# One-row bias products in the gated layer, fewer groups with the maximum subtracted on VectorE, new orders

## What was changed

The biases of gate and value come in as one row each instead of 128 equal rows. GpSimd multiplies the rows by the reciprocal of the weight scale (rows). For each sequence TensorE transposes the column of activation scales to one row (rT), which ScalarE copies out, and starts each of the four banks with a float32 product of that row and 512 columns of the bias row (GB); the bf16 products of GV are added on top. ScalarE takes the silu straight from the bank, with its scale, and one VectorE instruction scales the value bank and multiplies it by the gate. SHIFTED loses self attention and keeps groups 1 and 5 of eight in each cross attention. The orders of all four engines are new; of the warm steps in the last layer 21 products are left of 39.

```diff
-SHIFTED = {0: (1, 3), 1: (1, 3, 5, 7), 4: (1, 3, 5, 7)}
+SHIFTED = {1: (1, 5), 4: (1, 5)}
...
     "PE": (
-        "... i.y j.S3 j.PV2 j.PT4 j.PO0 j.PT5 j.PV3 j.PT6 j.PV4 j.PV5 j.PT7 j.PV6 k.xqT j.PO1 j.PV7 j.PO2 "
-        "k.GV0 k.GV1 k.GV2 j.oT0 k.warm3 j.y k.GV3 k.warm15 l.xqT k.warm2 l.GV0 l.GV1 l.GV2 l.GV3 k.warm4 k.hT0 "
-        "k.warm9 k.hT1 k.y l.warm5 l.hT0 l.hT1 l.warm1 l.y"),
+        "... j.PT2 j.PT3 i.y j.S3 j.PV2 j.PT4 j.PO0 j.PT5 j.PV3 j.PV4 j.PT6 j.PV5 j.PT7 j.PO1 k.rT j.PV6 j.PV7 k.GB3 "
+        "j.PO2 k.GB1 k.GB0 j.oT0 k.GB2 k.xqT j.y k.GV0 k.GV1 k.GV2 k.GV3 k.warm7 l.rT k.warm1 l.xqT l.GB0 l.GB2 "
+        "l.GB1 l.GV0 l.GV1 l.GV2 l.GB3 l.GV3 k.warm5 k.hT0 k.hT1 l.warm1 k.y l.warm4 l.hT0 l.warm1 l.hT1 l.warm1 "
+        "l.y"),
     "ACT": (
-        "... j.PT7 k.xqT j.ov2 k.gate0 j.oT0 k.gate1 l.xqT k.round0 k.round1 "
-        "l.gate0 k.hT0 l.gate1 k.hT1 l.round0 l.round1 l.hT0 l.hT1"),
+        "... j.PT7 k.rT j.ov2 j.oT0 k.xqT k.gate0 k.gate1 l.rT l.xqT l.gate0 l.gate1 k.round0 k.round1 k.hT0 k.hT1 "
+        "l.round0 l.round1 l.hT0 l.hT1"),
     "DVE": (
-        "... i.xn j.M7 k.quant0 k.quant1 j.o0 k.quant2 k.quant3 i.ternary8 j.rec1 j.rec2 j.o1 j.o2 k.gate0 k.value0 "
-        "k.gate1 k.hidden0 j.y j.stats j.aggr j.var k.value1 j.xn l.quant0 k.hidden1 l.quant1 l.quant2 l.quant3 "
-        "k.hscale0 k.hscale1 l.gate0 l.gate1 k.round0 l.value0 l.value1 l.hidden0 l.hidden1 k.round1 l.hscale0 "
-        "l.hscale1 k.y k.stats l.round0 k.aggr l.round1 k.var k.xn l.y l.stats l.aggr l.var l.xn"),
+        "... j.rec2 j.o2 i.ternary8 j.y j.stats j.aggr j.var k.hidden0 j.xn l.quant0 l.quant1 l.quant2 l.quant3 "
+        "k.hidden1 k.hscale0 k.hscale1 l.hidden0 l.hidden1 k.round0 k.round1 l.hscale0 l.hscale1 k.y l.round0 "
+        "l.round1 k.stats k.aggr k.var k.xn l.y l.stats l.aggr l.var l.xn"),
...
+                def rT_step(s, ph=ph):
+                    pe.wait_ge(sem["quant"], ph.at("quant", s, 3))
...
+                    pe.transpose(front[0:1, 2 * T:3 * T], q1[:, s, 3:4], ident[:, :]).then_inc(sem["r_ps"], 1)
...
+                def GB(s, r, ph=ph):
+                    e, q = r // 2, r % 2
+                    pe.wait_ge(rows_scaled, 2)
+                    pe.wait_ge(sem["r_sb"], ph.at("r_sb", s))
+                    if s == 0:
+                        pe.wait_ge(sem["pT_sb"], cross1.at("pT_sb", NB - 1))
+                    else:
+                        name = "h_ready" if e else "silu"
+                        pe.wait_ge(sem[name], ph.at(name, s - 1, q))
+                    pe.matmul(bank[r][:, :], inv_scale[0:1, s, :], bit_rows[e][:, q * 512:(q + 1) * 512],
+                              start=True, stop=False)
...
                 def GV(s, r, ph=ph):
...
-                                       start=(c == 0), stop=(c == DC - 1))
+                                       start=False, stop=(c == DC - 1))
...
                 def gate(s, q, ph=ph):
-                    act.wait_ge(sem["gpre"], ph.at("gpre", s, q))
-                    nc.scalar.activation(g_act[s][:, q * 512:(q + 1) * 512], g_pre[s][:, q * 512:(q + 1) * 512],
-                                         ACT.Silu).then_inc(sem["silu"], 1)
+                    act.wait_ge(sem["quant"], ph.at("quant", s, 6))
+                    act.wait_ge(sem["gv_ps"], ph.at("gv_ps", s, q))
+                    nc.scalar.activation(g_act[s][:, q * 512:(q + 1) * 512], bank[q][:, :], ACT.Silu,
+                                         scale=q1[:, s, 4:5]).then_inc(sem["silu"], 1)
...
-                def gate(s, q, ph=ph):
...
-                    V.scalar_tensor_tensor(out=g_pre[s][:, cols], in0=bank[q][:, :], scalar=q1[:, s, 4:5],
-                                           in1=w["bit_bg"][:, cols], op0=ALU.mult, op1=ALU.add).then_inc(sem["gpre"], 1)
-
-                def value(s, q, ph=ph):
...
-                    V.scalar_tensor_tensor(out=val[s][:, cols], in0=bank[2 + q][:, :], scalar=q1[:, s, 5:6],
-                                           in1=w["bit_bv"][:, cols], op0=ALU.mult, op1=ALU.add).then_inc(sem["val"], 1)
-
                 def hidden(s, q, ph=ph):
...
-                    V.tensor_tensor(hid[s][:, cols], g_act[s][:, cols], val[s][:, cols],
-                                    ALU.mult).then_inc(sem["h_ready"], 1)
+                    V.scalar_tensor_tensor(out=hid[s][:, cols], in0=bank[2 + q][:, :], scalar=q1[:, s, 5:6],
+                                           in1=g_act[s][:, cols], op0=ALU.mult, op1=ALU.mult).then_inc(sem["h_ready"], 1)
...
+                def scale_rows(s, e, ph=ph):
...
+                    P.tensor_tensor(bit_rows[e], bit_rows[e], gamma[0:1, 1, e:e + 1].to_broadcast([1, F]),
+                                    ALU.mult).then_inc(rows_scaled, 1)
```

More of the change, by code:

```diff
@@ L86 @@
     "PE": (
[15 rows of a table removed]
-    "ACT": (
[13 rows of a table removed]
-    "DVE": (
[6 rows of a table removed]
-        "e.var f.zT e.xn f.W0 g.down g.norm f.W1 f.D0 g.Q0 g.Q1 f.A f.D1 g.R0 g.Q2 f.y f.stats f.aggr f.var g.Q3 "
[8 rows of a table removed]
-        "l.hscale1 k.y k.stats l.round0 k.aggr l.round1 k.var k.xn l.y l.stats l.aggr l.var l.xn"),
[15 rows of a table added]
+        "l.y"),
+    "ACT": (
[14 rows of a table added]
+    "DVE": (
[14 rows of a table added]
+        "l.round1 k.stats k.aggr k.var k.xn l.y l.stats l.aggr l.var l.xn"),
     "POOL": (
[L134 to L137, removed]
+        "a.K0 a.v b.v a.K1 b.K0 b.K1 c.kx c.K0 c.K1 c.K2 a.var c.q c.qT d.kx c.K3 b.var d.qT d.K0 d.K1 d.q d.K2 "
+        "d.K3 c.var e.xT d.var e.D0 e.D1 e.var g.down g.norm f.xT g.Q0 f.D0 f.D1 g.Q1 g.Q2 g.vl f.var g.Q3 h.down "
+        "h.norm h.Q0 h.vl h.Q1 h.Q2 h.Q3 i.kx g.var i.q i.K0 i.K1 i.K2 j.kx i.K3 i.qT j.K0 h.var j.qT j.q j.K1 "
+        "k.rows0 j.K2 j.K3 k.rows1 i.var k.residual j.var l.residual k.var l.var"),
 }
@@ L192, in build_decoder @@
         if ph.kind == "bit":
-            ph.signals(quant=8, xqT_ps=1, xqT_sb=1, gv_ps=4, gpre=2, silu=2, val=2, h_ready=2, hquant=5,
+            ph.signals(quant=8, xqT_ps=1, xqT_sb=1, gv_ps=4, silu=2, h_ready=2, r_ps=1, r_sb=1, hquant=5,
                        h_round=2, hq_ready=2, hT_ps=2, hT_sb=2)
@@ L329, in build_decoder @@
         g_act = [kd[s][:, F:2 * F] for s in range(NB)]
-        val = [kd[s][:, 2 * F:3 * F] for s in range(NB)]
         hid = [kd[s][:, 3 * F:4 * F] for s in range(NB)]
@@ L350, in build_decoder @@
             w[name] = raw[:, 2 * F * i:2 * F * (i + 1)]
-        w["bit_bg"] = w_vo[:, 0:4, :].rearrange("p h c -> p (h c)")
-        w["bit_bv"] = w_vo[:, 4:8, :].rearrange("p h c -> p (h c)")
+        w["bit_bg"] = w_vo[0:1, 0:4, :].rearrange("p h c -> p (h c)")
+        w["bit_bv"] = w_vo[0:1, 4:8, :].rearrange("p h c -> p (h c)")
+        bit_rows = (w["bit_bg"], w["bit_bv"])
+        inv_scale = sb("inv_scale", [1, NB, T])
         sem = {name: ctx.enter_context(nc.semaphore(name)) for name in totals}
@@ L368, in build_decoder @@
         filled, zeroed = semaphore("filled"), semaphore("zeroed")
+        rows_scaled = semaphore("rows_scaled")
         tables, angles, table_sin = semaphore("tables"), semaphore("angles"), semaphore("table_sin")
@@ L749, in Y @@
                                   start=(f == 0), stop=False)
+                def rT_step(s, ph=ph):
+                    pe.wait_ge(sem["quant"], ph.at("quant", s, 3))
+                    for read in front_read(ph, s):
+                        pe.wait_ge(*read)
+                    pe.transpose(front[0:1, 2 * T:3 * T], q1[:, s, 3:4], ident[:, :]).then_inc(sem["r_ps"], 1)
                 def xqT_step(s, ph=ph):
                     pe.wait_ge(sem["quant"], ph.at("quant", s, 5))
-                    for read in front_read(ph, s):
-                        pe.wait_ge(*read)
+                    pe.wait_ge(sem["r_sb"], ph.at("r_sb", s))
                     fb = front[:, :].bitcast(BF16)
@@ L765, in GV @@
                         pe.wait_ge(wsum, WSUM_STEPS)
[L767 to L771, removed]
                     for c in range(DC):
@@ L794, in _ @@
                     "ru": ru, "zT": zT_step, "spread": spread_step, "H": H, "D": Dl, "A": A_step, "Y": Y,
-                    "xqT": xqT_step, "GV": GV, "hT": hT_step}
+                    "rT": rT_step, "xqT": xqT_step, "GB": GB, "GV": GV, "hT": hT_step}
             walk("PE", phases, steps)
@@ L929, in hidden, with rT_step @@
                                          bank[q][:, :], ACT.Gelu_apprx_tanh).then_inc(sem["h1" if k else "h0"], 1)
+                def rT_step(s, ph=ph):
+                    act.wait_ge(sem["r_ps"], ph.at("r_ps", s))
+                    nc.scalar.copy(inv_scale[0:1, s, :], front[0:1, 2 * T:3 * T]).then_inc(sem["r_sb"], 1)
                 def xqT_step(s, ph=ph):
@@ L956, in _ @@
                     "wabs": weight_abs, "H": lambda s, q, f=hidden: f(s, 0, q), "D": lambda s, q, f=hidden: f(s, 1, q),
-                    "xqT": xqT_step, "gate": gate, "round": round_step, "hT": hT_step}
```

(37 more changed lines are left out.)

## The program it belongs to

```python
# self attention of layer 0 (16 heads, causal) and both cross attentions (32 heads)
attn = softmax(scores, axis=-1)
# the last feed-forward layer
def bit_linear(x, w, b):
    gamma_x = clip(max(abs(x), axis=-1, keepdims=True), 1e-05, None)
    scale_x = 127.0 / gamma_x
    x_dq = clip(round(x * scale_x), -128.0, 127.0) / scale_x
    gamma_w = clip(mean(abs(w)), 1e-05, None)
    w_dq = clip(round(w / gamma_w), -1.0, 1.0) * gamma_w
    return einsum('bsd,hd->bsh', x_dq, w_dq) + b
gate = silu(bit_linear(x, gate_w, gate_b))     # 256 -> 1024
val = bit_linear(x, val_w, val_b)              # 256 -> 1024
return bit_linear(gate * val, out_w, out_b)    # 1024 -> 256
```

## Where the time went without the edit

| | |
|---|---|
| time, median of 3 | 211.82 us (211.81 to 211.9) |
| profiled execution, its time | 210.67 us |
| its span, slowest core | 208.8 us (cores: 207.6 to 208.8) |
| granted TensorE clock, by core | 0.994 to 1.000 |
| busy, PE / DVE / ACT / POOL | 189.8 / 148.6 / 124.6 / 63.3 us |
| chain that ended last | PE 67%, DVE 16%, issue 6%, ACT 4%, DMA 3%, POOL 2% |

### One profiled run, no edit

How to read it: one execution, slowest core, us unless ns; L and a number is a source line. 1 busy time by engine, 2 the same in 40 slices (tenths; PEclk the granted TensorE clock), 3 DMA queues, 4 the chain that set the end, 5 groups by cost and what they waited for, 6 DMA issues and landing times.

```text
span 208.8 us, 4218 instructions; the slowest of 8 cores (207.6 to 208.8 us)
## 1 busy us (share of the span) xinstructions
PE 189.8 (91%) x1459; PEld 139.3 (67%) x1468; DVE 148.6 (71%) x392; ACT 124.6 (60%) x305; POOL 63.3 (30%) x91
## 2 busy tenths in 40 slices
PE   8699989999999999799969897999999999988981
PEld 8455554477755689588858797797876645457760
DVE  0098477683486926872777979896698769999983
ACT  2047776687788936415688483645384979870550
POOL 6031373337102003401427524404706270201021
PEclk9999999999999999999999999999999999999999
DMA  3979999960050059500000000000006300000001
GB/s 58 278 179 298 323 314 258 276 181 3 9 191 5 2 143 279 185 0 3 0 0 0 0 3 2 3 0 2 0 3 120 106 3 0 2 5 0 0 3 50
DMA packets 9365, 17.17 MB, mean 82 GB/s; under 512 B 4256, under 2 KB 6560, under 8 KB 8320
## 3 DMA queue, kind: packets, MB, share of 16 engines
q1 hardware_dynamic: 9344, 16.90, 28.6%
HBM read 16.63 MB, written 0.26 MB: 81 GB/s over the span
## 4 chain that ended last, share of the span: by engine, by line
PE 67%; DVE 16%; issue 6%; ACT 4%; DMA 3%; POOL 2%; SPq 0%; POOLq 0%; DVEq 0%; ACTq 0%
PE bank L582 9%; PE bank L575 9%; PE bank L655 6%; PE bank L610 4%; PE bank L541 4%; PE bank L715 4%; PE bank L748 3%; DVE kdiag L1079 3%; DMA w_self<-in_self_qkv 3%; PE bank L600 3%; PE bank L673 2%; PE bank L486 2%; PE bank L555 2%; PE bank L726 2%; PE bank L717 2%
## 5 line engine op out<-in xcount | busy, mean ns | idle before, releaser
L1085 DVE TENSOR_REDUCE row_max<-bank 128x4 f32<-128x512 f32 x48 | 31.7, 682 | 10.9 <-PE bank L575 10.2
L869 ACT ACTIVATE probs<-bank,row_max 128x128 f32<-128x128 f32 x112 | 33.6, 376 | 6.6 <-DVE row_max L1085 5.6
L876 ACT COPY probsT<-bank 128x512 f32<-128x512 f32 x48 | 27.9, 595 | 12.4 <-PE bank L582 10.9
L582 PE MATMUL bank<-ident,probs 128*128 128x128 f32 x192 | 28.7, 279 | 0.3 <-ACT probs L861 0.2
L1425 POOL TENSOR_TENSOR rs<-var,minus_half 128x1 f32<-128x1 f32 x12 | 7.2, 599 | 65.2 <-DVE var L1169 65.2
L582 PEld LDWEIGHTS bank<-ident,probs 128*128 128x128 f32 x192 | 21.4, 142 | 7.8 <-ACT probs L861 3.6
L575 PE MATMUL bank<-kdiag,qkT 64*128 64x512 f32 x80 | 22.6, 641 | 0.1
L465 PE MATMUL bank<-ones 128*128 128x128 f32 x126 | 17.8, 294 | 1.0 <-POOL ones L1356 1.0
L465 PEld LDWEIGHTS bank<-ones 128*128 128x128 f32 x126 | 16.7, 208 | 1.8 <-POOL ones L1356 1.0
L1410 POOL TENSOR_TENSOR kdiag<-qkT,cross_mask 128x512 f32<-128x512 f32 x16 | 16.3, 1042 | 2.0 <-ACT qkT L827 2.0
L1094 DVE TENSOR_TENSOR probs<-bank,row_max 128x512 f32<-128x512 f32 x20 | 13.7, 686 | 1.7 <-PE bank L582 0.8
(11 more groups left out here) (207 smaller groups left out, 395.6 us busy)
## 6 DMA issues: line engine op xcount, KB each, us to landing
raw<-in_lat_o SPq DMA_DIRECT2D x1, 2048.0 KB, 20.1
w_lora_w<-in_lora_w SPq DMA_DIRECT2D x1, 1280.0 KB, 20.2
raw<-in_lat_kv SPq DMA_DIRECT2D x1, 1024.0 KB, 9.1
w_lora_w<-in_lat_q SPq DMA_DIRECT2D x1, 1024.0 KB, 13.3
w_lora_w<-in_lora_w SPq DMA_DIRECT2D x1, 1024.0 KB, 6.1
raw<-in_bit_gate SPq DMA_DIRECT2D x1, 1024.0 KB, 7.7
raw<-in_bit_val SPq DMA_DIRECT2D x1, 1024.0 KB, 10.4
raw<-in_bit_out SPq DMA_DIRECT2D x1, 1024.0 KB, 14.0
```

The costliest lines, as they stand in the source:

```text
L582: mm = pe.transpose(s_bank(ph, s, g)[:, j * T:(j + 1) * T], probs[:, g % 2, j, :], ident[:, :])
L869: nc.scalar.activation(probs[:, g % 2, j, :], s_bank(ph, s, g)[:, j * T:(j + 1) * T], ACT.Exp, bias=row_max[:, slot(ph, s, g), j:j + 1]).t ...
L876: nc.scalar.copy(probsT[:, g % 2, :, :].rearrange("p h t -> p (h t)"), s_bank(ph, s, g)[:, :]).then_inc(sem["pT_sb"], 1)
L1085: V.tensor_reduce(row_max[:, slot(ph, s, g), :], s_bank(ph, s, g)[:, :].rearrange("p (h t) -> p h t", h=HG), AX_X, ALU.max, negate=True).t ...
```

## Timing with the edit

The edit cost 6.0% of the run time.

The changed kernel takes 224.82 us (median of 4 runs, 224.03 to 225.31) against 211.86 for the kernel before: a ratio of 1.0605 (95% interval 1.0571 to 1.0639), 12.8 us slower. The ratios in this document leave out executions in which half of the chip's cores lagged at a lower clock; 12.8 us is worked out from the ratio, and the two medians differ by 13.0. The prediction was 212.3 us, 210.2 at the lowest and 213.7 at the highest.

The account below looks back on a forecast made before the run. It took TensorE to bound the last cross attention (19.32 of 20 us busy) and VectorE the last layer (9.69 of 10). 1.0 + 0.65 - 0.4 - 0.8 = 0.45 us slower: 212.3 us, range 210.2 to 213.7.

Parts of the forecast that it names:

- One product alone I estimate at 0.87 us: Last layer, TensorE: one added float32 product of 512 columns takes 0.87 us; eight are added.
- On the way to the layer norm that l needs: about 1 us later: For k, four added products stand ahead of j's last steps on TensorE, delaying that layer norm about 1 us.
- 0.65 more: For l, gate and value banks fill in 3.5 us against 2.85 us of VectorE work saved: 0.65 us slower.
- 0.4 us back: Last layer: l's rounding goes ahead of k's statistics, a gain of 0.4 us.
- I give removed subtractions and new orders together a gain of 0.8 us: Attention units: 12 subtractions fewer on VectorE, more exponentials on ScalarE, and new orders: 0.8 us faster in all.
- something to lose: Last cross attention: about 2.5 us more on ScalarE, 18.9 beside TensorE's 19.3, so little to win, something to lose.
- The one-row products fit into TensorE's waits, as 18 warm products did: Rival, last layer: added products fill waits, most of l's 2.85 us VectorE saving comes through, 210.3 us; chance faster 0.38.

Follow-up runs that it names:

- attention part alone: Kernel before with no VectorE subtraction in self attention, groups 1 and 5 in cross attention, new orders there, old last layer: 214.77 us, ratio 1.0139.
- subtraction alone, old orders: Kernel before with the maximum subtracted on VectorE only in groups 1 and 5 of each cross attention; orders and last layer as before: 213.39 us, ratio 1.0101.

## Review

### Why the prediction was wrong

The prediction said 212.3 us and 0.45 us slower; the kernel takes 224.8 and is 12.8 us slower. The direction was right, and the size was off by a factor of 28. Units named here are i and j (last cross attention) and k and l (last layer), one for each of a core's two sequences.

**Main cause: TensorE's clock fell to half behind the one-row bias products.** The prediction priced every product at 2.4 GHz, the clock at which the kernel before ran, and put the loss of that clock at nothing, without a reason. The added products did not hold it: in the changed kernel the granted clock is 0.50 from 190 to 196 us and 0.58 from 202 to 208, with TensorE busy all 6.00 us of both. With the same products over 128 rows the ratio to the kernel before is 1.027, and 1.023 where 127 of the rows are zero, against 1.0605: 7.1 to 7.9 us of the 12.8 are won back. With 128 rows no core lost the clock at k's bias products, where with one row all eight did. With the kernel before left as it was and only its unread warm products cut to one row, the clock falls too and the time rises by 3.7%. The Trainium skill, "TensorE: Matmul & The Clock Gate", section "What's actually happening", has a hardware block set the clock "based on how busy the PE has been recently". The trace agrees for waits: without the bias products the clock fell to 0.79 where TensorE worked 4.45 of 6 us. It does not agree where busy is read as the busy time of these rows: at one row of 128 TensorE was busy 6.00 of 6.00 us and the clock stayed at 0.50. The measurement decides.

The other terms are read from the times between the starts of the layer norms' last steps (us), on core 4 and, where the clock differs between cores, on a second core:

| kernel | unit a to i | i to j | j to l | sum |
|---|---|---|---|---|
| before | 147.71 | 9.85 | 16.47 | 174.03 |
| changed, core 4 | 148.47 | 15.60 | 19.82 | 183.89 |
| changed, core 5 (slowest) | 148.45 | 17.84 | 21.18 | 187.47 |
| bias products over 128 rows, 127 zero, core 4 (full clock) | 148.46 | 12.49 | 16.72 | 177.67 |
| the same, core 1 (clock lost once) | 148.47 | 12.50 | 18.41 | 179.38 |
| attention part alone | 148.48 | 10.51 | 16.76 | 175.75 |
| subtraction alone, old orders | 149.34 | 10.36 | 16.47 | 176.17 |

**"One product alone I estimate at 0.87 us": close.** Three in a row at full clock, six records, take 2.81 us to the end of the last, 0.94 each. No row of the kernel before shows the 0.87.

**"On the way to the layer norm that l needs: about 1 us later": mis-sized.** At full clock the step from i to j is 12.49 us against 10.51 with the old last layer: 2.0 us. VectorE starts on j's output projection (y) 9.28 us behind i's last step against 8.49, so the products ahead of it cost 0.8 us, about as forecast. The other 1.2 us lie behind y: the table load of the silu, which the prediction did not see. Before, ScalarE loaded the table at 183.94, ahead of the silu's operand; now the load comes after y, and VectorE, whose order has the product with the silu's result (hidden) ahead of the normalisation, waits. From the timeline of the kernel with 127 zero rows:

```profile
189.35 0.42 DVE L1177 TENSOR_TENSOR z<-bank,xb 128x256 f32<-128x256 f32 x1 [2.16 <-PE bank L658]
189.82 1.28 ACT L959 ACT_TABLE_LOAD   x1 [1.02 <-PE bank L788]
191.12 1.26 ACT L959 ACTIVATE kdiag<-bank,q 128x512 f32<-128x512 f32 x2
191.89 0.75 DVE L1324 SCALAR_TENSOR_TENSOR kdiag<-bank,q,kdiag 128x512 f32<-128x512 f32 x1 [1.20 <-ACT kdiag L959]
192.56 0.40 DVE L1194 TENSOR_SCALAR xs<-z,mv,rs 128x256 f32<-128x256 f32 x1
```

VectorE stands idle for 1.20 us until that silu; the load is 1.28 us. That without the load VectorE would not have waited is worked out from these rows, no run took the load away. The Trainium skill, "ScalarE: Activation LUTs", section "What ACT_TABLE_LOAD costs", has about 1283 ns for the load and about 1380 ns for a drain with it. The trace agrees on the load and shows no such drain: in the kernel before, ScalarE ends its last copy at 183.92 and starts the silu at 185.62, only 1.70 us later with the load between.

**"0.65 more" for l, "0.4 us back": together they come to nothing, not to 0.25.** From j to l it is 16.72 us at full clock against 16.47 before, which looks like the forecast; but the old last layer behind the new attention part takes 16.76 by itself, so the new last layer adds nothing there. The two terms were not measured apart. The clock made 19.82 of it on core 4 and 21.18 on the slowest core.

**"I give removed subtractions and new orders together a gain of 0.8 us": wrong in sign.** That part alone takes 1.014 times the time of before (1.007 to 1.021), and it is 1.7 us longer on every core. With the subtraction changed in the old orders the kernel took 1.010 times (1.006 to 1.014), so ScalarE's exponentials by head are what costs: the waits of the weight loads of TensorE's transposes for exponentials grew from 6.1 to 9.1 us there, and those of the transposes from 0.2 to 2.3. The prediction had seen that there was "something to lose", with ScalarE at 18.9 of 20 us beside TensorE at 19.3, and still booked a gain without a row for it. In that stretch of the changed kernel, 160 to 180 us, ScalarE came to 17.50. On core 4 the new orders won back 0.4 us of 2.1.

**"The one-row products fit into TensorE's waits, as 18 warm products did", the prediction's way to a faster kernel: the wrong question.** They stand in some of those places, but the warm products spanned 128 rows and the one-row products do not. With the kernel before's own warm products cut to one row the clock fell on all eight cores.

In sum, by core 4: 6.2 us clock, 1.7 attention, 2.0 before j's layer norm, and about nothing in the last layer's remainder, together 9.9 us. The measured 12.8 is the slowest core's. There the same stretches take 187.47 us against 174.03, 13.4 more, and what core 5 has beyond core 4 is the clock too: from a to i the changed kernel's eight cores agree within 0.1 us, at full clock, and behind i, where the clock falls, they spread from 182.3 to 187.5 in the sum. Against 177.67 at full clock the falling clock costs the slowest core 9.8 us. Padding to 128 rows won back less, 7.1 to 7.9 us; in those kernels two of the eight cores still lost the clock once, which cost them 1.7 us.

### What to carry to other kernels

Before you add products to TensorE, ask whether they keep its clock, and read the granted clock of a stretch beside its busy time: 6.00 of 6.00 us busy at 0.50 is half an engine. A bias by a product over one row is cheap in data only; if a kernel has to have it, padding the weights with zero rows costs the same columns and here won back 7.9 of 12.8 us. It does not guard the clock against waits: two cores of eight still lost it once. Before you take work off one engine, look at who waits for the engine that gets it, and where the first instruction of a new activation table comes to stand.

### What the runs showed of the hardware

- TensorE's granted clock fell to 0.50 while it was busy without a break, behind float32 products over one row, of 512 columns in the changed kernel and of 128 in the kernel before with its warm products cut to one row. For these products, numbers of rows between 1 and 128 were not tried.
- With 128 rows, filled or with 127 of them zero, the clock stayed at 1.00 through k's bias products on all eight cores. At l's, behind a stretch with 4.33 to 4.35 of 6 us busy, it fell once on two of eight cores in either kernel (0.50 to 0.57 from 196 to 198 us) and held on the six others.
- A record of the product takes 587 ns at least over one row, and 592 over 128: the rows cost no time by themselves. These are the duration lines of the bias products, of the changed kernel (core 5) and of that with 128 filled rows (core 1):

```profile
L778 PE MATMUL bank<-w_vo,inv_scale x16: 587/1054/1217, 184.8 to 208.1; 1*128 1x512 f32 x16
```

```profile
L778 PE MATMUL bank<-w_vo,inv_scale x16: 592/592/697, 187.7 to 202.9; 128*128 128x512 f32 x16
```

Minimum, median and maximum in ns: with one row the median is 1054, at the low clock; with 128 it is the minimum.
